# k and v windows of the first layer's first half on four row tiles, in whole pieces

## The edit

In the first half, k and v no longer run as window jobs. Four jobs (`first_job`), in the order piece 1, side blocks, piece 2, piece 0, make both channel halves at once: each block of 128 pixels is taken band by band, 32 partitions (one band's channels) as a stationary operand of 32 x 128 in one of four row tiles, with the 32 x 64 weights `wkv_rows` moving, each band into a bank of its own (0 to 3). ScalarE evicts bands 0 and 1 of a piece, VectorE bands 2 and 3 and the side blocks. After each of these jobs comes one pair of q jobs, now in banks 4 to 7. All copies for the odd patches of the first half are issued after the evictions, by channel half; nothing of the first half's k and v is left between the convolution steps. That GpSimd cuts all of q's strips is so in both kernels.

```diff
@@ line 67
     kv.insert(len(NEW_PIECES[half]), (SIDE, NEW_PIECES[half], None))
+    if half == 0:
+        kv = []
     return kv + [(Q, row, (par, a)) for par in range(2) for row in range(2) for a in range(2)] if cc == 0 else kv
...
 JOBS = [(part, job) for part in PARTS for job in window_jobs(*part)]
-FIRST_JOB = {part: min(n for n, (p, _) in enumerate(JOBS) if p == part) for part in PARTS}
-END_JOB = {part: 1 + max(n for n, (p, _) in enumerate(JOBS) if p == part) for part in PARTS}
+END_JOB = {part: sum(p <= part for p, _ in JOBS) for part in PARTS}
+FIRST_JOB = {part: END_JOB[part] - sum(p == part for p, _ in JOBS) for part in PARTS}
 N_KV = {part: sum(p == part and job[0] != Q for p, job in JOBS) for part in PARTS}
 LAST_BANKS = 4, 5, 6, 7, 6
-JOB_BANK = [n % WINDOW_BANKS if p != PARTS[-1] else LAST_BANKS[n - FIRST_JOB[PARTS[-1]]] for n, (p, _) in enumerate(JOBS)]
+TABLE_BANKS = (5, 6, 7, 4)
+JOB_BANK = [TABLE_BANKS[n % 4] if p[0] == 0 else n % WINDOW_BANKS if p != PARTS[-1] else LAST_BANKS[n - FIRST_JOB[PARTS[-1]]]
+            for n, (p, _) in enumerate(JOBS)]
 N_JOBS = len(JOBS)
@@ line 103
 ODD_Q = END_JOB[1, 0] - NQP // NWP
+FIRST_KV = [(KV, i) for i in NEW_PIECES[0]]
+FIRST_KV.insert(1, (SIDE, None))
+def first_act(n):
+    return sum(kind == KV for kind, _ in FIRST_KV[:n])
@@ line 151
-DATA, N_DATA = columns([("wkv", 2 * P), ("wq", P), ("proj", BLK * C), ("alpha", EXPERTS), ("ln_w", C), ("ln_b", C)]
+DATA, N_DATA = columns([("wkv", 2 * P), ("wkv_rows", 2 * C), ("wq", P), ("proj", BLK * C), ("alpha", EXPERTS), ("ln_w", C), ("ln_b", C)]
                        + [(v, 1) for v in VECS])
@@ line 164
 GNB = 4
-TABLE_BANKS = (5, 6, 7, 4)
 K_BANKS = TABLE_BANKS + (5, 4, 6, 7)
@@ line 236
         cw["l3a"], cw["l3b"] = conv_w(l3w[:, 0:CW]), conv_w(l3w[:, CW:2 * CW])
-        wkv, wq = d("wkv").rearrange("p (s n) -> p s n", s=2), d("wq")
+        wkv, wq, wkv_rows = d("wkv").rearrange("p (s n) -> p s n", s=2), d("wq"), d("wkv_rows")
         w3, proj = d("w3"), d("proj").rearrange("p (g o) -> p g o", g=BLK)
@@ line 334
         win_full, win_ev = sem("win_full"), sem("win_ev")
+        first_full, first_ev_act, first_ev_dve = sem("first_full"), sem("first_ev_act"), sem("first_ev_dve")
         odd_land = {part: sem("odd_land%d%d" % part) for part in PARTS}
@@ line 432
+        def first_windows(i, cc, g):
+            return kvt[:, slot(i, cc), 0, :, :, 0:NEO].rearrange("p v c (m g) -> p (v c) m g", g=BLK)[:, :, :, g:g + BLK // 2]
+        def first_banks(cc, g):
+            return ps[:, g:g + BLK // 2, :].rearrange("p g (m s k) -> p s k m g", m=NM, s=2)[:, cc]
+        def first_side_windows(i):
+            return kvt[:, slot(i, 0):slot(i, 1) + 1:SLOTS // 2, 0, :, :, NEO:].rearrange("p s v c g -> p s (v c) g")
+        def first_side_banks(at):
+            return ps[:, 0:BLK, 2 * C * at:2 * C * (at + 1)].rearrange("p g (s k) -> p s k g", s=2)
@@ line 533
+            def first_odd_windows(i, cc):
+                n = FIRST_KV.index((KV, i)) + 1
+                sp.wait_ge(first_ev_dve, max(n, FIRST_KV.index((SIDE, None)) + 1))
+                sp.wait_ge(first_ev_act, first_act(n))
+                even, odd = (kvt_flat[:, slot(i, cc), e] for e in range(2))
+                sp.dma_start(odd[0:NF], even[NF:P]).then_inc(odd_land[0, cc], 16)
+                sp.dma_start(odd[NF:P, 0:C * NE - BLK], even[0:NF, BLK:]).then_inc(odd_land[0, cc], 16)
@@ line 560
-            odd_windows((0, 0))
+            first, second, third = NEW_PIECES[0]
+            first_odd_windows(first, 0)
+            first_odd_windows(first, 1)
+            first_odd_windows(second, 0)
+            first_odd_windows(third, 0)
+            first_odd_windows(second, 1)
+            first_odd_windows(third, 1)
...
                 x_rows(n)
-            odd_windows((0, 1))
             for n in range(STEPS - 1, CH):
@@ line 650
                     if h == 0:
-                        pe.wait_ge(tq_ev, i + 1)
-                        pe.wait_ge(tq_swap, i + 1)
+                        pe.wait_ge(win_ev, jobs_in_bank(K_BANKS[n], END_JOB[0, 0]))
                     else:
@@ line 671
                 for n in (first, first + 1):
-                    if jobs_in_bank(JOB_BANK[n], n):
+                    if half == 0 and n < len(TABLE_BANKS):
+                        pe.wait_ge(tq_ev, n + 1)
+                        pe.wait_ge(tq_swap, n + 1)
+                    elif jobs_in_bank(JOB_BANK[n], n):
                         pe.wait_ge(win_ev, jobs_in_bank(JOB_BANK[n], n))
@@ line 715
+            def first_job(n):
+                if n:
+                    pe.wait_ge(first_ev_dve, n)
+                    pe.wait_ge(first_ev_act, first_act(n))
+                kind, i = FIRST_KV[n]
+                if kind == KV:
+                    blocks = [(i, m) for m in range(NM)]
+                else:
+                    blocks = [(piece, NM) for piece in sorted(NEW_PIECES[0])]
+                for at, (piece, m) in enumerate(blocks):
+                    for g in range(BLK):
+                        last = nc.tensor.matmul(ps[:, g, 2 * C * at:2 * C * (at + 1)], xn_flat[C * g:C * (g + 1), piece, P * m:P * (m + 1)],
+                                                wkv_rows[C * g:C * (g + 1), :], start=True, stop=True)
+                last.then_inc(first_full, 1)
@@ line 742
                 if odd:
-                    pe.wait_ge(odd_land[part], 32 * len(NEW_PIECES[half]))
+                    pe.wait_ge(odd_land[0, cc], 32 * len(NEW_PIECES[0]))
                     if half == 1:
-                        pe.wait_ge(odd_land[0, cc], 32 * len(NEW_PIECES[0]))
+                        pe.wait_ge(odd_land[part], 32 * len(NEW_PIECES[1]))
+                elif half == 0:
+                    pe.wait_ge(first_ev_dve, len(FIRST_KV))
+                    pe.wait_ge(first_ev_act, len(NEW_PIECES[0]))
                 else:
@@ line 908
             pe.wait_ge(data_land, 16)
-            windows(0, END_JOB[0, 0])
+            xn_ready(1)
+            xn_ready(2)
+            for n in range(len(FIRST_KV)):
+                if n == 1:
+                    xn_ready(0)
+                first_job(n)
+                windows(2 * n, 2 * n + 2)
             make_tk()
@@ line 1132
+            def first_job(n):
+                act.wait_ge(first_full, n + 1)
+                for cc in range(2):
+                    last = nc.scalar.activation(first_windows(FIRST_KV[n][1], cc, 0), first_banks(cc, 0), ACT.Copy)
+                last.then_inc(first_ev_act, 1)
@@ line 1195
                                      ACT.Copy).then_inc(tq_swap, 1)
-            windows(0, END_JOB[0, 0])
+            for n, (kind, _) in enumerate(FIRST_KV):
+                if kind == KV:
+                    first_job(n)
+                windows(2 * n, 2 * n + 2)
             for n in range(2 * STEPS):
@@ line 1497
                 nc.vector.tensor_copy(tqv[0:MQ, c0:c0 + BANK // NF, 0:NF], ps[0:MQ, bank, :].rearrange("p (c m) -> p c m", m=NF)).then_inc(tq_ev, 1)
+            for n, (kind, i) in enumerate(FIRST_KV):
+                dve.wait_ge(first_full, n + 1)
+                if kind == KV:
+                    for cc in range(2):
+                        last = nc.vector.tensor_copy(first_windows(i, cc, BLK // 2), first_banks(cc, BLK // 2))
+                else:
+                    for at, piece in enumerate(sorted(NEW_PIECES[0])):
+                        last = nc.vector.tensor_copy(first_side_windows(piece), first_side_banks(at))
+                last.then_inc(first_ev_dve, 1)
             for n in range(TK):
@@ line 2090
     put("wkv", wkv.reshape(P, 2, BLK, 2, CC).transpose(0, 3, 1, 4, 2))
+    put("wkv_rows", np.tile(kv.T.reshape(C, 2, 2, CC).transpose(0, 2, 1, 3).reshape(C, 2 * C), (BLK, 1)))
     put("wq", block_diagonal(a["L0_conv_q_w"][:, :, 0, 0].T).reshape(P, 2, BLK // 2, C).transpose(0, 1, 3, 2))
```

## What the kernel has to compute

```python
q = conv2d(conv2d(x, q_w, 0), q_dw, 1, groups=c)      # 1x1, then 3x3 depthwise
kv = conv2d(conv2d(x, kv_w, 0), kv_dw, 3, groups=2 * c)  # 1x1, then 7x7 depthwise
k, v = (kv[:, :c], kv[:, c:])
out = ifft2(fft2(patchify(q, 8)) * fft2(patchify(k, 8))).real
out = unpatchify(out)
out = (out - mu) / sqrt(var + 1e-5) * ln_w + ln_b      # over the channels
out = conv2d(out * v, proj_w, 0) + proj_b
x = x + L0(_gn(x)); x = x + L1(_gn(x)); x = x + L2(_gn(x)); x = x + L3(_gn(x))
```

## Baseline

| | |
|---|---|
| time, median of 3 | 309.12 us (308.48 to 309.22) |
| the profiled execution: time | 308.88 us |
| its span on the slowest core (cores: 305.5 to 307.1) | 307.1 us |
| TensorE matmul busy | 295.7 us (96%) |
| TensorE weight load busy | 200.4 us (65%) |
| VectorE, ScalarE, GpSimd busy | 203.7, 146.3, 128.5 us (66%, 48%, 42%) |
| share of the chain that ended last: TensorE, VectorE, ScalarE, GpSimd | 73%, 13%, 4%, 2% |
| granted TensorE clock, all cores | 0.997 to 1.0 |

### Its profile

The page is one execution under the profiler, slowest core; times in us unless marked ns, Lnnn a source line. Parts: engine busy times, 40 slices in busy tenths (PEclk is TensorE's granted clock), DMA queues, the critical chain, the costliest instruction groups (busy, mean ns, idle before and its releaser), DMA issues.

```text
span 307.1 us, 10293 instructions; the slowest of 8 cores (305.5 to 307.1 us)
## 1 busy us (share of the span) xinstructions
PE 295.7 (96%) x4494; PEld 200.4 (65%) x4494; DVE 203.7 (66%) x385; ACT 146.3 (48%) x275; POOL 128.5 (42%) x171
## 2 busy tenths in 40 slices
PE   8999999999999997999999999999999999899995
PEld 3599999998799892768863433335433334478684
DVE  2650665334896589793108729966999799897565
ACT  1076168888466662585351035100885200574841
POOL 2092087477744375292001070000900465692462
PEclk9999999999999999999999999999999999999999
DMA  6999505933443019205420004700046200036633
GB/s 163 301 325 312 183 4 129 238 99 90 96 100 81 4 35 289 43 4 119 98 46 2 0 0 114 171 2 0 3 94 143 49 0 2 2 98 165 163 140 137
DMA packets 11213, 31.06 MB, mean 101 GB/s; under 512 B 1856, under 2 KB 3392, under 8 KB 10592
## 3 DMA queue, kind: packets, MB, share of 16 engines
q1 hardware_dynamic: 11120, 30.27, 36.7%
q0 software_dynamic: 48, 0.13, 0.1%
HBM read 12.92 MB, written 2.10 MB: 49 GB/s over the span
## 4 chain that ended last, share of the span: by engine, by line
PE 73%; DVE 13%; issue 6%; ACT 4%; POOL 2%; DMA 1%; SPq 1%; POOLq 0%; ACTq 0%; DVEq 0%
PE ps L781 21%; PE ps L696 10%; PE ps L796 7%; PE ps L661 6%; PE ps L577 4%; PE ps L820 4%; DVE xs L1569 3%; PE ps L640 3%; PE ps L615 2%; PE ps L712 2%; PE ps L720 2%; DVE xs L1578 2%; PE ps L914 1%; PE ps L806 1%; PE ps L749 1%
## 5 line engine op out<-in xcount | busy, mean ns | idle before, releaser
L781 PE MATMUL ps<-arena 128*32 128x512 f32 (+3 forms) x840 | 84.4, 556 | 0.3 <-DMA arena<-arena 0.2
L781 PEld LDWEIGHTS ps<-arena 128*32 128x32 f32 x840 | 32.2, 108 | 49.8 <-issue 46.9
L696 PE MATMUL ps<-arena,tv 128*64 128x64 f32 x512 | 33.1, 223 | 0.0
L696 PE MATMUL ps<-arena,tk 128*64 128x64 f32 x512 | 33.0, 223 | 0.0
L696 PEld LDWEIGHTS ps<-arena,tk 128*64 128x64 f32 x512 | 31.2, 138 | 1.3 <-issue 0.4
L696 PEld LDWEIGHTS ps<-arena,tv 128*64 128x64 f32 x512 | 31.3, 138 | 1.1 <-issue 1.1
L1072 ACT ACTIVATE arena<-ps 64x512 f32<-64x512 f32 (+1 forms) x40 | 23.5, 588 | 16.3 <-PE ps L696 15.8
L1341 DVE TENSOR_TENSOR arena<-ps,arena 64x256 f32<-64x256 f32 x32 | 13.5, 422 | 16.2 <-ACT arena L1072 15.9
L577 PE MATMUL ps<-tk 128*128 128x512 f32 (+1 forms) x42 | 22.6, 678 | 1.5 <-DVE tk L1397 1.5
L1810 POOL TENSOR_TENSOR xs<-xs,arena 128x256 f32<-128x256 f32 x16 | 13.1, 843 | 23.6 <-DVE xs L1569 23.6
L1668 POOL TENSOR_TENSOR small<-small,const 128x1 f32<-128x1 f32 x4 | 2.2, 561 | 48.7 <-DVE small L1303 48.7
(11 more groups left out here) (174 smaller groups left out, 599.3 us busy)
## 6 DMA issues: line engine op xcount, KB each, us to landing
arena<-arena SPq DMA_DIRECT2D x32, 132.0 KB, 2.4
arena<-arena SPq DMA_DIRECT2D x16, 196.0 KB, 3.1
arena<-arena SPq DMA_DIRECT2D x10, 288.0 KB, 4.8
arena<-arena SPq DMA_DIRECT2D x10, 287.0 KB, 4.6
arena<-k_toeplitz SPq DMA_DIRECT2D x1, 2048.0 KB, 17.2
tv<-v_table SPq DMA_DIRECT2D x2, 1024.0 KB, 21.2
xs<-x_rows SPq DMA_DIRECT2D x8, 256.0 KB, 3.6
arena<-arena SPq DMA_DIRECT2D x16, 119.0 KB, 2.3
```

The costliest lines, as they stand in the source:

```text
L696: last = nc.tensor.matmul(ps[NF * v:NF * (v + 1), b, c:BANK:NCH], t[:, h, ch0 + c, :], kvt[:, slot_pair(half, cc, h), odd, v, ch0 - CC * c ...
L781: last = nc.tensor.matmul(ps[C * r:C * (r + 1), n if bank is None else bank, W * q.start:W * q.stop], w[:, r, dx, :], buf[:, q0 + q.start: ...
```

## Expected

The prediction took TensorE to set the time where the change acts. Its terms, -6.6 us of windows, +1.0 for gaps and +1.5 for the first product, summed to -4.1 us: 305.2 us, range 303.4 to 310.8.

## On the chip

Change in run time: +2.8%.

The changed kernel took 317.6 us (316.1 to 319.2), the kernel before 308.9 us: a ratio of 1.028, 95% interval 1.023 to 1.034. It is slower by 8.7 us, outside the range. Executions in which the cores of a whole die ran at a lower granted clock (328 us and more, of the kernel before too) are left out here and in all that follows.

The account below looks back on a forecast made before the run.

Parts of the forecast that it names:

- 6.6 us less in the convolutions: Between the convolutions: the first half's k and v windows leave TensorE's chain, saving 6.6 us.
- 1 us more in the first stage for gaps: First stage: the first q pair cannot start before GpSimd's strips, ready at 21.2 us; 1 us added.
- 1.5 us for a wait behind the batch-norm vectors: Third convolution: needs VectorE's first product, which stands behind batch-norm vectors ending at 44.6 us; 1.5 us charged.
- the first stage would stay about level: First stage: 216 new records at 28 ns cost 6.0 us, like the 6.0 us of windows there before.
- The cost of a record: New k/v matmuls: loads side by side, at most 112 ns a tile shared by four tiles, 28 ns a record.
- the rival by which loads go one after another: New k/v matmuls: loads serial whatever their rows, 58 ns a record, windows 12.5 us, kernel 310.5 us; slower given 0.30.
- the way named as the strongest one: Strongest way to slower: serial weight loads in the k/v matmuls cancel the saving, kernel 310.5 us; slower given 0.30.

## Afterwards

### Why the prediction was wrong

It forecast 305.2 us by three terms: 6.6 us less in the convolutions, 1 us more in the first stage for gaps, 1.5 us for a wait behind the batch-norm vectors. The kernel took 317.6 us.

**The step that failed: the first stage would stay about level.** It priced the new matmuls at the clock of the kernel before and gave no price to what they do to that clock. In the changed kernel the granted clock fell to 1.2 GHz on all eight cores before the table `tk`, for 3.4 to 24 us. That is the main cause of the slowdown. On the core where it fell first, after a wait of only 0.7 us for GpSimd's q strips, the way from the first k/v matmul to `tk` took 22.4 us, where the kernel before needed 12.0; the pieces, side blocks and q windows at full clock are 12.9 us, 13.6 us with that wait, so 8.8 us went there, and 2.3 us more in `tk` (9.8 us for 7.5). On the slowest core the first stage, `tk` and the convolutions together lost 8.0 us.

Two runs show it. Four full matmuls whose result nobody reads, 4.2 us of extra work, kept seven of eight cores at full clock up to `tk`, and the median core of each execution ended at 309.6 to 310.0 us in place of 312.6 to 312.9; the kernel's time, set by its slowest core, was 312.7 to 316.9 us and by its interval not clearly better. The same k/v windows in two row tiles of 64 partitions instead of four of 32 kept the clock on all eight cores there and took 309.3 us, 0.9995 of the kernel before (0.997 to 1.002).

**When it falls.** The four-tile form lost the clock after short waits. With the copies for the odd patches held back until `tk`, the longest wait of TensorE in this stage was 0.7 to 1.1 us on each core, and all eight lost the clock; in two tiles it was 0.5 to 1.3 us, and all eight kept it. Not every short wait cost the clock: in the changed kernel two cores lost it after 0.7 and 0.9 us for the strips, while five carried 0.6 to 0.9 us and lost it only at a later wait. Once at 1.2 GHz, the stage did not bring the clock back: TensorE was busy 4.00 of 4.00 us and stayed at 0.50 until the 128x128 matmuls of `tk`, on every core. The Trainium skill ("TensorE: Matmul & The Clock Gate", "What's actually happening") says that the clock gate is set by how busy the engine has been of late; here the profile's busy time does not tell it, since matmul records, whose ends are modelled, covered the whole stretch and the clock stayed at half. What in the two-tile form carries the clock, twice the rows, twice the columns per load or half the instructions, was not separated, and a four-tile stage without any wait and without added matmuls was not tried.

**A second trigger.** On six cores TensorE stood 1.2 to 3.9 us with no releaser, and the clock fell during this wait or within 2.1 us of its end. With the copies for the odd patches held back until `tk`, these waits shrank to 1.1 us at most there and appeared in the convolutions, where the copies then ran: they follow the copies. That they are instruction loads is inferred, but on strong grounds: all 80 waits of this kind that the profiles of the eight kernels show between 17 and 90 us (those of over 0.15 us, all cores) ended 1.2 to 1.7 us after the end of a 16 KB transfer of the instruction queue. On the slowest core this transfer lies inside the 3.9 us wait, with the DMA engines busy at 99%. The Trainium skill ("Runtime: NRT & Kernel Launch", "Instruction fetch mechanics") says that an engine's instructions are streamed in blocks of 16 KiB over a DMA queue of its own and that the cost is mostly hidden; the transfer has that size, and here up to 3.9 us were not hidden. The waits cost their own length too: on the slowest core 3.9 us, beside about 3 us that the clock cost in this stage, 1.0 in `tk` and 1.5 in a second fall in the convolutions. They are not the main cause: with the copies held the clock still fell on all cores and the kernel took 319.6 us.

**The cost of a record held.** The forecast said 28 ns for a record in four tiles, if weight loads run side by side; 31 ns were measured, and the rival by which loads go one after another (58 ns, 310.5 us) is refuted. Within one tile a record came about every 112 ns untiled, every 116 in two tiles and every 124 in four. So the kernel came out slower, but not by the way named as the strongest one. The Trainium skill ("TensorE: Matmul & The Clock Gate", "LDWEIGHTS (loading the stationary operand)") says that a load's time goes by its columns and not by its rows; the trace agrees: 186 ns at 32x128, 188 ns at 64x128, 192 ns at 128x128.

**The wait behind the batch-norm vectors** was rightly named and sized too small: 1.5 us forecast, 2.4 to 2.5 us measured on all cores. With the four full matmuls in place, making these vectors after the fourth product took the wait away and brought cores at full clock from 307.5 to 309.1 us down to 304.9 to 307.8 us.

**The convolutions** lost their 6.6 us of windows, but gained 3.3 us: about 2.5 us went to that wait and 1.0 us to a side effect that the forecast had not seen. Fewer jobs ahead shifted the last q jobs to other banks, and the inverse now waits for four evictions where it waited for two (2.12 us for 1.14). With the batch-norm vectors made later, seven of eight cores took 32.0 to 32.1 us for the convolutions in place of 37.5: a gain of 5.5 us, which leaves that 1.0 us.

At full clock and without the waits that have no releaser the sum would be 1.8 (13.8 us of first stage, with 0.9 us for the strips, for 12.0) - 6.6 + 2.5 + 1.0 = -1.3 us, an estimate from these rows, where -4.1 us was forecast.

### What to carry to other kernels

In this kernel a record's time fell with the number of row tiles only as far as its weight loads allowed, and their recorded time went by columns; the step from two tiles to four made a piece no shorter (1.94 us for 1.84 to 1.92). What it did do was to cost TensorE half its clock after waits of about 1 us and less, until 128x128 matmuls came. Before pricing such a stage at its records' cost, look for waits inside it and for where the next large matmuls stand, and prefer the form with fewer tiles where both cost the same. A change that lets a stage finish early should also be asked which one-time work (here batch-norm vectors) and which bank numbers were hidden behind it.

### What the runs showed of the hardware that was not expected

TensorE busy 4.00 of 4.00 us at a granted clock of 0.50 for four stretches in a row (22 to 38 us on one core): busy records alone did not bring the clock back. Short matmuls, at 31 ns a record, ran into waits of up to 3.9 us without a releaser while 288 KB copies were landing, and these moved with the copies when those were held back. Each of them ended 1.2 to 1.7 us after the end of a 16 KB transfer of the instruction queue.
